# A vision-tower block on eight cores: the first norm's root on 96x3 columns, three reorderings, and one product less

## The chip, the cores and the metric

The kernel runs on all 8 cores of one Trainium2 chip, each with 8 of the 64 images; the cores don't talk to each other. The metric is the device time in microseconds (us) of the slowest core. Everything is 32-bit floating point.

## The reference

For each image of 36 tokens by 256 features (a core has 8 x 36 = 288 tokens):

```
h = patches @ W_proj.T + b_proj + pos_emb
x = (h - mean(h)) / sqrt(var(h) + 1e-5)            # the first norm
q, k, v = x @ Wq.T + bq, x @ Wk.T + bk, x @ Wv.T + bv     # 16 heads of 16
sim = q k^T / 4 / (|temperature| + 0.1)
scores = sum over 5 frequencies f of alpha[head, f] * sin(2 pi sim / f + phi[head, f])
w = sigmoid(scores);  w = w / (sum(w) + 1e-10)
h = h + norm(w v @ Wo.T + bo) * gamma + beta       # the second norm
h = h + ffn((h - mean(h)) / sqrt(var(h) + 1e-5))   # the third norm
ffn: W_exp (256 -> 1024), 10 butterfly stages, gelu, 10 butterfly stages, W_con (1024 -> 256)
```

The butterflies are linear, so each group of ten is folded into its weight matrix: `W_exp` with the up butterfly becomes `w_up`, `W_con` with the down butterfly becomes `w_down`.

## The kernel before, in words

The program is written by hand: each engine has its own list of instructions, and semaphores join them. PSUM has 8 banks. `turn_order` gives every product that needs a bank a name, its bank and its turn on it; a product waits until the bank's former user has been drained (read out), and who reads it waits until it is filled.

**Front.** Six loads bring tokens and `W_proj`; TensorE multiplies (L398), VectorE adds the position (L1058) and subtracts the mean (`hc`, L1064), which TensorE gets by a product with a matrix of 1/256 (L409). ScalarE squares `hc` (L761), TensorE averages the squares with the same matrix (`token_variances`, L424), so that the variance of each token stands on all 128 partitions (128 x 288), ScalarE takes the root (`std`, L767), and VectorE the inverse on 128 x 288 (`rb`, L1073). Queries and keys are projected from the unscaled `hc` (`project`, L459) and scaled by `rb` when they are read out (`scaled`, L1080). Between `hc` and the inverse VectorE grows two sets of butterfly factors, `up_low` and `down_high` (`grow`, five steps each, L1035 and L1145).

**Scores and sine loop.** For each of two groups of 8 heads (`hg`), `scores` (L476, L485) fills two banks. Then ten rounds (5 frequencies x 2 groups) run through four engines: ScalarE, VectorE and GpSimd make parts of an argument `u` (L825, L1173, L988), GpSimd rounds it (L997), VectorE takes the fraction (L1161), ScalarE the sine (L830), and TensorE adds alpha times the sine to sums that stay in PSUM over five rounds (`accumulate`, L502). The sums of group 0 lie in banks 6 and 7, those of group 1 in banks 4 and 5. Bank 6 holds one 288-wide piece and one 72-wide piece, and what no product opened is set to zero by L588 (`zero_rest_of_sums`). `keep_clock` (L582) multiplies zeros.

**Folds.** The fold of the first five butterfly stages runs between these rounds: `fold_up_low` in two halves (L596) and `fold_down` (L608). ScalarE and VectorE read the halves out between their parts of the rounds. `accumulate(5)` opens bank 4, which `("fold", 1, 0)` has used; VectorE reads that out after its seventh fraction. The half-folded weights go to a scratch in DRAM and come back in another layout. All DMAs are issued by SyncE's queue in the order of its list: store of the up half (L361, two), store of the down half (L365, four), up read back (L369, four), down read back (L373, four). The second part of the up fold starts at L628 and needs the up read back; the second part of the down fold is L608's second use, `down_low`.

**Values and after.** `values` (L541, L550) multiplies the weights with the values into two banks per group, `divide` (L1237, L1241, L1245) divides by the sums, TensorE turns the result (L389), ScalarE and VectorE keep it (`oT`), and `out_proj` (L571) multiplies with `Wo`. Then come the second norm, the residual, the hidden products (L645, L652), and the end. The second norm's and the third norm's roots are already taken on 96 x 3; `spread_rstd` (L432) spreads the third one over the partitions by three products with the identity, which VectorE copies (L1035).

## Time and profile before

| | |
|---|---|
| time, median of 2 runs | 93.29 us (91.32 and 95.27) |
| the profiled execution | 88.32 us; span of its slowest core (6) 86.8 us |
| spans of the eight cores | 84.8 to 86.8 us |
| mean granted clock of TensorE | 1.00 on cores 0, 3, 5 and 7; 0.98 on cores 1, 2, 4 and 6 |
| busy on core 6 | TensorE 74.6 us (86%), VectorE 53.0 (61%), ScalarE 44.8 (52%), GpSimd 26.5 (31%) |
| instructions | 880 products, 140 VectorE, 98 ScalarE, 46 GpSimd |
| HBM | 8.46 MB read, 2.40 MB written |

The time of an execution is that of its slowest core and some 1.5 us around its span. All times of rows are counted from the start of the core's own span. "Idle before" is the time for which the engine waited ahead of the instruction, and behind the arrow stands what released it. TensorE does each 32-bit product in two passes, so that 7 products stand as x14.

### The profile page before, as it was taken

The page shows a single profiled execution, that of the slowest core. Times are in us where ns is not written, and L with a number is a line of the kernel's source. Part 1 is how long each engine was busy: PE and PEld are TensorE (multiplying, and loading weights), DVE is VectorE, ACT ScalarE, POOL GpSimd, SP SyncE. Part 2 cuts the span into 40 slices and gives each one's busy share as a digit, 9 for nine tenths or more (in the row PEclk, how much of TensorE's full clock was granted, in tenths as well). Part 3 has the DMA queues.
Part 4 walks back from the last instruction along what each step waited for, and adds up shares of the span by engine and source line. Part 5 has one row for each costly group of instructions (what it writes and reads, how often), then busy time and mean ns, then how long its engine had stood idle before and what let it go on. Part 6 is the DMA issues. An engine that isn't in the chain of part 4 may idle for free.

```text
span 86.8 us, 2591 instructions; the slowest of 8 cores (84.8 to 86.8 us)
## 1 busy us (share of the span) xinstructions
PE 74.6 (86%) x880; PEld 55.8 (64%) x880; DVE 53.0 (61%) x140; ACT 44.8 (52%) x98; POOL 26.5 (31%) x46
## 2 busy tenths in 40 slices
PE   2999888895299969999899999759988999999960
PEld 2986555672296728666488787538976577777730
DVE  4105955689956699999999937526888063223040
ACT  2406930380849898677778770301668497222200
POOL 6920000000036877787888740000300200000000
PEclk9999999999957999999999999999999999999999
DMA  0999999897750000436109789899110000000004
GB/s 0 272 149 272 273 316 336 294 337 276 238 177 0 11 0 8 173 81 208 35 0 234 219 205 224 177 209 181 24 2 1 8 0 0 0 0 0 0 0 136
DMA packets 6527, 11.01 MB, mean 127 GB/s; under 512 B 1716, under 2 KB 4980, under 8 KB 6004
## 3 DMA queue, kind: packets, MB, share of 16 engines
q1 hardware_dynamic: 6516, 10.86, 46.6%
q8 instruction: 7, 0.11, 0.6%
q14 instruction: 4, 0.03, 0.1%
HBM read 8.46 MB, written 2.40 MB: 125 GB/s over the span
## 4 chain that ended last, share of the span: by engine, by line
PE 45%; DMA 17%; SPq 9%; issue 8%; DVE 8%; ACT 6%; POOL 3%; DVEq 0%; ACTq 0%; POOLq 0%
PE bank L645 9%; DMA front<-in_front 9%; PE bank L652 8%; DMA w_exp<-up_scratch 7%; PE bank L502 6%; PE bank L618 4%; SPq L369 4%; SPq L365 3%; SPq L335 3%; PE bank L596 2%; DVE rb L1073 2%; PE bank L476 2%; PE bank L571 2%; PE bank L608 2%; POOL front L997 2%
## 5 line engine op out<-in xcount | busy, mean ns | idle before, releaser
L502 PE MATMUL bank<-front,alpha_diag 128*128 128x288 f32 (+1 forms) x60 | 13.4, 371 | 0.5 <-DVE half_down L1035 0.5
L502 PEld LDWEIGHTS bank<-front,alpha_diag 128*128 128x128 f32 x60 | 9.3, 190 | 3.4 <-issue 1.7
L1161 DVE SCALAR_TENSOR_TENSOR front<-front,u 128x648 f32<-128x648 f32 x10 | 9.7, 967 | 0.2
L997 POOL TENSOR_SCALAR front<-u 128x648 f32<-128x648 f32 x10 | 8.8, 879 | 2.8 <-DVE u L1173 1.2
L645 PE MATMUL bank<-xnT,w_up 128*128 128x288 f32 x32 | 9.0, 412 | 0.7 <-DVE xnT L1122 0.7
L830 ACT ACTIVATE front<-front 128x648 f32<-128x648 f32 x10 | 7.3, 743 | 2.8 <-DVE front L1161 2.8
L652 PE MATMUL bank<-gT,w_down 128*128 128x288 f32 x32 | 8.6, 408 | 0.0
L398 PE MATMUL bank<-front 128*128 128x288 f32 x24 | 7.4, 447 | 0.6 <-DMA front<-in_front 0.5
L645 PEld LDWEIGHTS bank<-xnT,w_up 128*128 128x128 f32 x32 | 5.8, 190 | 2.6 <-issue 1.2
L1134 DVE TENSOR_TENSOR acc<-bank,rb 128x288 f32<-128x288 f32 x8 | 3.5, 455 | 6.5 <-PE bank L645 6.3
L652 PEld LDWEIGHTS bank<-gT,w_down 128*128 128x128 f32 x32 | 6.0, 190 | 1.8 <-issue 0.3
L892 ACT ACTIVATE gT<-acc,hid_bias 128x288 f32<-128x288 f32 x8 | 4.1, 530 | 5.8 <-DVE acc L1134 5.7
L1004 POOL TENSOR_SCALAR x_rest<-xnT 128x256 f32<-128x256 f32 x2 | 0.8, 428 | 19.5 <-DVE xnT L1184 19.5
L398 PEld LDWEIGHTS bank<-front 128*128 128x128 f32 x24 | 4.8, 214 | 2.9 <-issue 1.8
L988 POOL TENSOR_SCALAR u<-s,turns 128x72 f32<-128x72 f32 x10 | 6.0, 602 | 2.0 <-ACT s L808 1.1
L786 ACT ACTIVATE alpha_diag<-small 128x128 f32<-128x128 f32 x15 | 4.5, 388 | 4.0 <-DMA small<-in_small 4.0
L957 POOL TENSOR_TENSOR rstd<-var,half_pow 96x3 f32<-96x3 f32 x2 | 1.7, 851 | 15.2 <-DVE var L1100 15.2
L1173 DVE TENSOR_SCALAR u<-s,turns 128x288 f32<-128x288 f32 x10 | 5.7, 572 | 0.8 <-ACT s L810 0.8
L582 PE MATMUL bank<-zeros 128*128 128x128 f32 x20 | 4.5, 398 | 1.7 <-POOL zeros L1006 1.7
L476 PE MATMUL bank<-qm,kT 32*32 32x72 f32 x128 | 3.1, 259 | 2.8 <-ACT qm L776 2.8
L582 PEld LDWEIGHTS bank<-zeros 128*128 128x128 f32 x20 | 4.2, 302 | 1.9 <-issue 1.7
L825 ACT ACTIVATE u<-s,turns 128x288 f32<-128x288 f32 x10 | 5.2, 525 | 0.1
(130 smaller groups left out, 134.9 us busy)
## 6 DMA issues: line engine op xcount, KB each, us to landing
front<-in_front SPq DMA_DIRECT2D x6, 272.0 KB, 6.0
w_exp<-in_w_exp SPq DMA_DIRECT2D x1, 1028.0 KB, 13.2
up_scratch<-half_up SPq DMA_DIRECT2D x2, 514.0 KB, 4.5
w_exp<-up_scratch SPq DMA_DIRECT2D x4, 257.0 KB, 5.6
w_con<-in_w_con SPq DMA_DIRECT2D x1, 1024.0 KB, 15.8
down_scratch<-half_down SPq DMA_DIRECT2D x4, 256.0 KB, 4.2
w_con<-down_scratch SPq DMA_DIRECT2D x4, 256.0 KB, 7.6
w_attn<-in_wqk SPq DMA_DIRECT2D x1, 512.0 KB, 9.3
```

The lines of the kernel that those rows point to most:

```text
L398: ins = pe.matmul(tiles[ek][:, 0:TOKENS], w_tok[:, k, ek * P:(ek + 1) * P], xT[:, k, :], start=(k == 0), stop=(k == KC - 1))
L476: ins = pe.matmul(out, kT[rows, hg, img * TOK:img * TOK + MAINK], qm[rows, hg, :, img * TOK:(img + 1) * TOK], start=True, stop=True, skip_ ...
L502: ins = pe.matmul(held[hg][PART_BANK[x]][:, PART_AT[x]:PART_AT[x] + width], alpha_diag[:, hg, x * NF + f, :], n[:, c % NBUF, x * MAIN:x * ...
L582: pe.matmul(banks[bank][:, 512 - cols:], zeros[:, 0:P], zeros[:, 0:cols], start=start, stop=True, skip_group_check=True)
L645: ins = pe.matmul(b[:, 0:TOKENS], w_up[:, k, m * P:(m + 1) * P], xnT1[:, k, :], start=(k == 0), stop=(k == EC - 1))
L652: ins = pe.matmul(y_tile(ek), w_down[:, m, ek * P:(ek + 1) * P], gT[:, m, :], start=(m == 0), stop=(m == NB - 1))
L825: act.activation(part(u[:, c % UBUF], 0), part(s[:, hg], 0), ACT.Identity, bias=turns[:, at:at + 1], scale=1.0 / FREQS[f]).then_inc(u_read ...
L830: act.activation(n[:, c % NBUF, :], n[:, c % NBUF, :], ACT.Sin, scale=-SIN_SCALE).then_inc(sin_ready, 1)
L988: pool.tensor_scalar(u[:, c % UBUF, 2 * MAIN:], s[:, hg, 2 * MAIN:], 1.0 / FREQS[f], turns[:, at:at + 1], ALU.mult, ALU.add).then_inc(u_re ...
L997: pool.tensor_scalar(n[:, c % NBUF, :], u[:, c % UBUF, :], 1.0, ROUND, ALU.mult, ALU.add).then_inc(rounded, 1)
L1161: dve.scalar_tensor_tensor(out=n[:, c % NBUF, :], in0=n[:, c % NBUF, :], scalar=ROUND, in1=u[:, c % UBUF, :], op0=ALU.subtract, op1=ALU.su ...
L1173: dve.tensor_scalar(part(u[:, c % UBUF], 1), part(s[:, hg], 1), 1.0 / FREQS[f], turns[:, at:at + 1], ALU.mult, ALU.add).then_inc(u_other_r ...
```

## The change

There are seven edits.

1. **Root on 96x3.** `token_variances` now takes the squares as the stationary operand and one column of the averaging matrix as the moving one, so that the variance of 288 tokens lands as 96 x 3. Root and inverse are taken there, and the inverse is spread by `spread_rstd("rb", 0)` (three products) and copied by VectorE (`keep_root`).
2. The new product `rb` stands between the two halves of the first query projection, and the banks of the projections shift by one turn.
3. **`down_high` to GpSimd.** Its five growing steps leave VectorE and stand on GpSimd ahead of its first use of `x_rest`.
4. `keep_clock` ahead of the projections multiplies 512 columns into bank 6 in place of 128 into bank 7. It thereby sets bank 6 to zero, and `zero_rest_of_sums` goes.
5. **`accumulate(0)`** stands ahead of `fold_up_low(0)`.
6. `values` does all of one bank before the next, and `divide` takes bank by bank for group 0 as well.
7. **SyncE** issues the up read back ahead of the stores of the down half.

```diff
-    front += [("mu",), ("var",), ("k", 0), ("q", 0), ("k", 1), ("q", 1)]
+    front += [("mu",), ("var",), ("k", 0), ("rb",), ("q", 0), ("k", 1), ("q", 1)]
...
+            sp.wait_ge(up_stored, 16 * 2)
+            for g in range(DIAG):
+                sp.dma_start(w_exp[g * SPAN:(g + 1) * SPAN, :, :].rearrange("p b e -> p (b e)"), up_rows[g])\
+                  .then_inc(loaded["up_back"], 16)
             for g in range(DIAG):
                 wait_drained(sp, "fold", 1, g)
             for g in range(DIAG):
                 sp.dma_start(down_rows[g], half_down[g * SPAN:(g + 1) * SPAN, :, :].rearrange("p b e -> p (b e)"))\
                   .then_inc(down_stored, 16)
-            sp.wait_ge(up_stored, 16 * 2)
-            for g in range(DIAG):
-                sp.dma_start(w_exp[g * SPAN:(g + 1) * SPAN, :, :].rearrange("p b e -> p (b e)"), up_rows[g])\
-                  .then_inc(loaded["up_back"], 16)
...
-                    ins = pe.matmul(b[:, 0:TOKENS], averages[:, :], sq[:, k, :], start=(k == 0), stop=(k == EC - 1))
+                    for tt in range(NT):
+                        ins = pe.matmul(b[0:TT, tt:tt + 1], sq[:, k, tt * TT:(tt + 1) * TT], averages[:, 0:1],
+                                        start=(k == 0 and tt == 0), stop=(k == EC - 1), skip_group_check=True)
...
-            keep_clock(1)
+            keep_clock(1, cols=512, bank=BANKS - 2)
             pe.wait_ge(loaded["wqk"], 16)
             project("k", 1, 0, (0,))
             token_variances()
             project("k", 1, 0, (1,))
-            project("q", 0, 0)
+            project("q", 0, 0, (0,))
+            spread_rstd("rb", 0)
+            project("q", 0, 0, (1,))
...
             main_values(1)
+            accumulate(0)
             pe.wait_ge(loaded["w_exp"], 16)
             pe.wait_ge(grow_step["up_low"], HALF)
             fold_up_low(0)
             main_values(2)
-            accumulate(0)
-            zero_rest_of_sums()
...
-                drain(act.activation(std[:, :], b[:, 0:TOKENS], ACT.Sqrt, bias=eps[:, 0:1]), "var")
+                drain(act.activation(std[:, :], b[0:TT, 0:NT], ACT.Sqrt, bias=eps[0:TT, 0:1]), "var")
...
             pool.wait_ge(pool_init, POOL_INIT)
+            for r in range(HALF):
+                grow("down_high", r)
             pool.wait_ge(loaded["small"], 16)
...
-                dve.reciprocal(rb[:, :], std[:, :]).then_inc(rb_ready, 1)
+                dve.reciprocal(rstd[:, 0, :], std[:, :]).then_inc(rstd_ready[0], NT)
+
+            def keep_root():
+                b = wait_filled(dve, "rb")
+                drain(copy(rb[:, :], b[:, 0:TOKENS]), "rb")
...
-            for h in ("up_low", "down_high"):
-                for r in range(HALF):
-                    grow(h, r)
+            for r in range(HALF):
+                grow("up_low", r)
             inverse_deviations()
+            keep_root()
...
-            divide(0, (0, 1))
-            for vp in range(2):
-                divide(1, (vp,))
+            for hg in range(HG):
+                for vp in range(2):
+                    divide(hg, (vp,))
```

In the program that results, TensorE's list between the token means and the second scores was this before (`bank<-hc,w_attn` are the projections, `bank<-sq,averages` the variances):

```order
L582 MATMUL bank<-zeros 128x128
L459 MATMUL bank<-hc,w_attn 128x288
L424 MATMUL bank<-sq,averages 128x288 x2
L459 MATMUL bank<-hc,w_attn 128x288 x7
L476 MATMUL bank<-qm,kT 32x2x36 x32
```

and is this after the change:

```order
L583 MATMUL bank<-zeros 128x512
L460 MATMUL bank<-hc,w_attn 128x288
L424 MATMUL bank<-averages,sq 96x1 x6
L460 MATMUL bank<-hc,w_attn 128x288 x2
L433 MATMUL bank<-small,rstd 128x96 x3
L460 MATMUL bank<-hc,w_attn 128x288 x5
L477 MATMUL bank<-qm,kT 32x2x36 x32
```

The spreading products stand behind two of the seven projections that follow the variances, and five come behind them.

VectorE's list from `hc` to the first scaled projections was this before (`grown_...` are the growing steps, `raw` the scaled projections):

```order
L1064 TENSOR_TENSOR hc<-h,bank 128x288 x2
L1035 COPY grown_up_low<-f_up_low 128x16
L1145 TENSOR_TENSOR grown_up_low<-f_up_low,grown_up_low 128x32
L1145 TENSOR_TENSOR grown_up_low<-f_up_low,grown_up_low 128x64
L1145 TENSOR_TENSOR grown_up_low<-f_up_low,grown_up_low 128x128
L1145 TENSOR_TENSOR grown_up_low<-f_up_low,grown_up_low 128x256
L1035 COPY grown_down_high<-f_down_high 128x16
L1145 TENSOR_TENSOR grown_down_high<-f_down_high,grown_down_high 128x32
L1145 TENSOR_TENSOR grown_down_high<-f_down_high,grown_down_high 128x64
L1145 TENSOR_TENSOR grown_down_high<-f_down_high,grown_down_high 128x128
L1145 TENSOR_TENSOR grown_down_high<-f_down_high,grown_down_high 128x256
L1073 RECIPROCAL rb<-std 128x288
```

and is this after the change:

```order
L1063 TENSOR_TENSOR hc<-h,bank 128x288 x2
L1034 COPY grown_up_low<-f_up_low 128x16
L1148 TENSOR_TENSOR grown_up_low<-f_up_low,grown_up_low 128x32
L1148 TENSOR_TENSOR grown_up_low<-f_up_low,grown_up_low 128x64
L1148 TENSOR_TENSOR grown_up_low<-f_up_low,grown_up_low 128x128
L1148 TENSOR_TENSOR grown_up_low<-f_up_low,grown_up_low 128x256
L1072 RECIPROCAL rstd<-std 96x3
L1034 COPY rb<-bank 128x288
L1083 TENSOR_TENSOR raw<-bank,rb 128x288 x2
```

Five instructions have left VectorE here, the inverse is on 96x3, and one copy has come in; the five steps stand on GpSimd between its memsets and `x_rest`.

SyncE's list of scratch transfers is this after the change (before, the second and third rows stood the other way round):

```order
L360 DMA up_scratch<-half_up 128x4x257 x2
L363 DMA w_exp<-up_scratch 32x2056 x4
L368 DMA down_scratch<-half_down 32x2048 x4
L372 DMA w_con<-down_scratch 32x8x256 x4
L375 DMA hid_scratch<-bias_high 4x32x8
```

The read back of the up half now waits for its two stores before any store of the down half is issued.

## Rows read from the trace of the kernel before

**Rows 1.** Spans and mean granted clock of two cores.

```profile
core 3: 86.4 us, clock 1.000
core 6: 86.8 us, clock 0.980
```

**Rows 2.** Timeline of VectorE, core 6: start, duration, instruction, idle before.

```profile
17.65 0.17 DVE L1035 COPY grown_down_high<-f_down_high 128x16 f32<-128x16 f32 x1
...
19.29 1.94 DVE L1073 RECIPROCAL rb<-std 128x288 f32<-128x288 f32 x1
21.41 0.82 DVE L1080 TENSOR_TENSOR raw<-bank,rb 128x288 f32<-128x288 f32 x2 [0.17 <-DVE rb L1073]
```

**Rows 3.** Timeline of TensorE, core 6, variances to scores.

```profile
16.04 1.18 PE L424 MATMUL bank<-sq,averages 128*128 128x288 f32 x4
...
23.37 1.91 PE L476 MATMUL bank<-qm,kT 32*32 32x72 f32 x64 [2.75 <-ACT qm L776]
```

**Rows 4.** Timeline of ScalarE, core 6: the root.

```profile
17.32 0.50 ACT L767 ACTIVATE std<-bank,eps 128x288 f32<-128x288 f32 x1 [1.09 <-PE bank L424]
```

**Rows 5.** Groups of core 6 by form: busy, mean ns of one, idle before.

```profile
L1241 DVE RECIPROCAL rden<-den 100x16 f32<-100x16 f32 x4 | 0.9, 238 | 0.2
```

**Rows 6.** Timeline of core 6: the third norm's spreading and its first user.

```profile
68.99 0.91 PE L432 MATMUL bank<-small,rstd 96*128 96x96 f32 x6
...
70.01 0.46 DVE L1035 COPY rb<-bank 128x288 f32<-128x288 f32 x1 [3.01 <-PE bank L432]
70.64 0.46 DVE L1134 TENSOR_TENSOR acc<-bank,rb 128x288 f32<-128x288 f32 x1 [0.17 <-DVE rb L1035]
```

**Rows 7.** Timeline of GpSimd, core 6: growing of a like set of factors.

```profile
48.72 2.23 POOL L968 TENSOR_TENSOR grown_down_low<-f_down_low,grown_down_low 128x32 f32<-128x32 f32 x4
```

**Rows 8.** Timeline of core 5: GpSimd and VectorE in the sine loop.

```profile
36.51 0.32 POOL L988 TENSOR_SCALAR u<-s,turns 128x72 f32<-128x72 f32 x1
...
39.29 0.73 POOL L997 TENSOR_SCALAR front<-u 128x648 f32<-128x648 f32 x1
40.11 0.97 POOL L988 TENSOR_SCALAR u<-s,turns 128x72 f32<-128x72 f32 x1
...
40.12 0.85 DVE L1161 SCALAR_TENSOR_TENSOR front<-front,u 128x648 f32<-128x648 f32 x1 [0.75 <-POOL front L997]
```

**Rows 9.** Stretch of core 6: busy time of five engines, TensorE's granted clock, DMA.

```profile
23.40:25.80 2.40, 2.40 (x92) 2.20 (x96) 1.57 (x5) 1.09 (x3) 0.82 (x2) 0.56 0.68 236
```

**Rows 10.** Timeline of TensorE, core 5: scores, first fold, sums of group 1.

```profile
22.87 1.20 PE L476 MATMUL bank<-qm,kT 32*32 32x72 f32 x64 [2.76 <-ACT qm L776]
...
29.97 0.94 PE L596 MATMUL bank<-w_exp,grown_up_low 32*32 32x257 f32 x32 [1.20 <-ACT s L810]
...
42.10 3.82 PE L502 MATMUL bank<-front,alpha_diag 128*128 128x288 f32 x18 [0.95 <-DVE half_down L1035]
```

**Rows 11.** Timeline of TensorE, core 6: sums of group 1; second up fold; second down fold.

```profile
43.42 3.82 PE L502 MATMUL bank<-front,alpha_diag 128*128 128x288 f32 x18 [0.45 <-DVE half_down L1035]
...
57.66 0.62 PE L628 MATMUL bank<-diag_up,w_exp 128*1 128x128 f32 x16 [0.96 <-DMA w_exp<-up_scratch]
...
67.57 1.49 PE L608 MATMUL bank<-w_con,grown_down_low 32*32 32x256 f32 x64
```

**Rows 12.** Timeline of VectorE, core 6: the last turned values.

```profile
56.80 0.46 DVE L1035 COPY oT<-bank 128x288 f32<-128x288 f32 x1 [1.06 <-PE bank L389]
```

**Rows 13.** Core 3, line 628: what TensorE waited for, us, times.

```profile
  DMA w_exp<-up_scratch: 0.3, 1
```

**Rows 14.** Core 6, line 361: durations ns, first and last start; then landing.

```profile
L361 SPq DMA_DIRECT2D up_scratch<-half_up x2: 377/385/393, 34.8 to 38.8; - x2
...
DMA to landing us min/median/max: 4.3/4.5/4.7
```

**Rows 15.** Timeline of SyncE's queue, core 6: the scratch transfers.

```profile
47.65 3.62 SPq L369 DMA_DIRECT2D w_exp<-up_scratch  x4
51.98 1.80 SPq L373 DMA_DIRECT2D w_con<-down_scratch  x4
```

More of the change, by code:

```diff
@@ L222, in build @@
         hc_ready = sem("hc_ready")
-        rb_ready = sem("rb_ready")
         sq_ready = sem("sq_ready")
@@ L503, in accumulate @@
                                     alpha_diag[:, hg, x * NF + f, :], n[:, c % NBUF, x * MAIN:x * MAIN + width],
-                                    start=(f == 0 and x < 2), stop=(f == NF - 1), skip_group_check=True)
+                                    start=(f == 0 and x < 2 and (hg, x) != (0, 0)), stop=(f == NF - 1),
+                                    skip_group_check=True)
                 ins.then_inc(acc_done, 1)
@@ L536, in values @@
                 out = [open_turn(pe, "val", hg, vp) for vp in range(2)]
-                for img in range(IMGS):
-                    vp, c, sl = img // 4, img // 2 % 2, img % 2
-                    for par in range(2):
-                        c0 = (c * 2 + par) * 4 * VW
-                        pe.matmul(out[vp][SLOT * sl:SLOT * sl + TOK, c0:c0 + 4 * VW],
-                                  acc[:, hg, ACC_AT[par] + img * TOK:ACC_AT[par] + (img + 1) * TOK],
-                                  v_main[:, img, 2 * hg + par, :], start=(c == 0 and par == 0), stop=False,
-                                  skip_group_check=True)
-                for c in range(2):
-                    for vp in range(2):
+                for vp in range(2):
+                    for img in range(4 * vp, 4 * vp + 4):
+                        c, sl = img // 2 % 2, img % 2
+                        for par in range(2):
+                            c0 = (c * 2 + par) * 4 * VW
+                            pe.matmul(out[vp][SLOT * sl:SLOT * sl + TOK, c0:c0 + 4 * VW],
+                                      acc[:, hg, ACC_AT[par] + img * TOK:ACC_AT[par] + (img + 1) * TOK],
+                                      v_main[:, img, 2 * hg + par, :], start=(c == 0 and par == 0), stop=False,
+                                      skip_group_check=True)
+                    for c in range(2):
                         for sl in range(2):
@@ L583, in keep_clock @@
                               skip_group_check=True)
-            def zero_rest_of_sums():
-                free = held[0][0][:, ACC_AT[1]:]
-                pe.matmul(free, zeros[:, 0:P], zeros[:, 0:512 - ACC_AT[1]], start=False, stop=True, skip_group_check=True)
             def fold_up_low(r):
@@ L1341, in _ @@
             grow_matrices()
-            divide(0, (0, 1))
-            for vp in range(2):
-                divide(1, (vp,))
+            for hg in range(HG):
+                for vp in range(2):
+                    divide(hg, (vp,))
             drain_turned()
```

9 lines of the change are left out of this document (4 added, 5 removed).

## The prediction, made before the changed kernel was run

> **What bounds the kernel now.** The spans come first [rows 1]: core 6 is the slowest at 86.8 us, core 3 follows at 86.4 us. The two are slow for different reasons. On core 3 the granted clock was full throughout, on core 6 its mean was 0.98, and its first scores came behind 2.75 us in which TensorE had no work [rows 3]; in the stretch from 23.40 us its granted clock was 0.56, so most of it at the lower of the two levels, 1.2 GHz [rows 9]. The reader is to see in the chain of waits that the time before these scores is VectorE's: the growing steps, then an inverse on 128x288 of 1.94 us, then the scaled projections at 21.41 us [rows 2]. Next comes the sine loop. TensorE looks nearly full there, but on core 5 it stands still for 1.20 us ahead of the first fold and for 0.95 us ahead of the sixth sum, and the latter wait ends with a copy that stands behind the seventh fraction in VectorE's list [rows 10]. VectorE in turn waits there for GpSimd [rows 8]. Then TensorE works from the sixth sum to the end of the values without a gap, and last it waits for the up read back, 0.96 us on core 6 [rows 11] and 0.3 us on core 3 [rows 13]. Behind this it is TensorE's work that sets the end, and the change touches nothing of it.
>
> **The root, the inverse and the growing steps (edits 1 to 3).** These go together, since they stand on one path. I count on core 6.
>
> Variances: before, they began at 16.04 us and the root at 17.32 us [rows 3, 4]. Now there are six products with one moving column each. No row has this form. From below they cost next to nothing, some 1.0 us less than before. From above, a pass that spreads or turns 96 columns takes 0.91/6 = 0.15 us [rows 6], and twelve of them 1.8 us, 0.6 us more than the 1.18 us. The row's last pass holds the pipeline's tail, so I take the middle: no change, root at about 17.35 us. The root on 96x3 costs at least a small instruction's 0.2 us and at most the old 0.50 us [rows 4]; it is done at 17.6 us.
>
> VectorE: `down_high` began there at 17.65 us and lasted to 19.29 us, 1.64 us [rows 2]. So `up_low` ends at 17.6 us, just when the root is there. The inverse on 96x3 costs at most the 0.24 us of one on 100x16 [rows 5]. It is ready at 17.9 us.
>
> TensorE: behind the variances, done near 17.1 us, come two projections of some 0.5 us each, so that the three spreading products start at 18.15 us. They don't wait for the inverse, which has 0.25 us to spare. From the first of such products to VectorE's copy it took 70.01-68.99 = 1.02 us and from the copy to its first user 0.63 us [rows 6]. The first scaled projection so starts at 18.15+1.02+0.63 = 19.8 us in place of 21.41 us: **1.6 us** earlier. The four projections that follow end near 21.3 us, 0.6 us later than before, and the scores, which followed the first scaled projection by 23.37-21.41 = 1.96 us [rows 2, 3], want to start at 21.8 us. The longer `keep_clock` costs nothing: it fills time in which TensorE waited for `hc`.
>
> GpSimd: the four larger growing steps take 2.23 us there [rows 7]. Its own next work, `x_rest`, waits for tokens scaled by `rb`, so GpSimd's time is covered. But the factors were there when VectorE took them at 17.65 us [rows 2], and their load is issued second behind that of `up_low`; so I count on these steps running beside `up_low` on VectorE. In the sine loop one small GpSimd instruction takes 0.32 us alone and 0.97 us where it starts together with a fraction on VectorE, which reads two tensors of SBUF, and neither the fraction nor the rounding (0.73 us) overlaps with the other [rows 8]. So the cost on VectorE is between nothing and all of GpSimd's steps, some 2.4 us. The nearest row is the growing of `down_low`, which ran beside VectorE's growing of the matrices in 2.23 us [rows 7] and so wasn't tripled by it; by this I take a value near the low end, 0.45 us of delay, of which 0.25 us is spare: **minus 0.2 us**. The GPSIMD Engine Reference of the Trainium skill (Specifications) says that GpSimd shares its SBUF interfaces with VectorE and contends with VectorE instructions that have two SBUF inputs; the growing steps have two. By that rule alone every step would be serial and the gain of this part near zero; the sum above doesn't use it, and the last rival below has its price from rows.
>
> Together the scores start **1.4 us** earlier.
>
> **The clock at the scores.** TensorE's idle time ahead of them falls from 2.75 us to about 0.7 us. On half of the cores (those with a mean of 0.98 in the table) the clock fell there. What it cost: from the scores to the sixth sum it took 43.42-23.37 = 20.05 us on core 6 [rows 3, 11] and 42.10-22.87 = 19.23 us on core 5, whose scores ran at the full level (1.20 us against 1.91 us) [rows 10]. So **0.8 us** for core 6, nothing for core 3.
>
> **The sums ahead of the fold, the product that goes (edits 4, 5).** On core 5 TensorE uses the 1.20 us in which it waited for the fold's banks for a sum that takes about 1.4 us, and loses 0.35 us of zeros. It gets ahead by about 1.0 us. But the sixth sum waits for VectorE's copy [rows 10], and the rounds are set by GpSimd and VectorE that take turns: 0.32+0.73+0.85 = 1.90 us a round [rows 8]. Nothing in the change shortens a round. TensorE's lead turns into a longer wait, 2.0 us in place of 0.95 us. **0 us.** ScalarE's readings of the first fold come up to 0.5 us later and those of the second 1 us earlier; both are covered by its waits.
>
> **Values and division (edit 6).** TensorE's order after the values is fixed: turn group 0, `out_proj(0)`, turn group 1. It didn't wait for VectorE's divisions there. What ends last before the second up fold is the copy of the turned values at 56.80+0.46 = 57.26 us [rows 12]. Earlier divisions change none of this: **0 us**, and if the new order of products shares the array worse, at most some tenths lost.
>
> **The read back (edit 7).** Before, it was issued at 47.65 us, behind four stores [rows 15]. The two up stores are issued by 38.8 us and land in 4.7 us at most [rows 14], so now it can start at 43.5 us less the shift, 4 us earlier relative to the rest. The wait for it goes. What is late next is the copy of `oT`: `out_proj(1)`, which followed the bias fold, starts at about 57.4 us in place of 58.2 us. So **0.8 us** on core 6 and 0.15 us on core 3, where TensorE waited 0.3 us. What is queued behind the moved wait on SyncE are the down stores and the down read back. The four issues took 3.62 us; the down read back, issued from 51.98 us, is needed at 67.57 us [rows 11, 15]. Even 3.6 us later it is covered.
>
> **Sum.** Core 6: 86.8-1.4-0.8-0.8 = 83.8 us. Core 3: 86.4-1.4-0.15 = 84.85 us, and it becomes the slowest. The slowest core so gains 86.8-84.8 = 2.0 us. Against the profiled execution's own 88.32 us that is 86.3 us, a gain of 2.3%. The two timed runs lie above that execution, at 91.32 and 95.27 us, median 93.29 us. Less 2.0 us, the lower one gives 89.3 us and the median 91.3 us. I name the middle of these two, **90.3 us**.
>
> **The rivals.**
>
> *The shift is smaller.* GpSimd's steps hold VectorE for 1 us, or the twelve small passes cost their upper bound. The gain of the slowest core is then 1.0 to 1.5 us: 86.8 to 87.3 us on the scale of the profiled execution, 91.0 us on the one named. For it speaks that the factors land just when VectorE begins; against it that the whole overlap is short. Chance 0.18, within 2%.
>
> *The clock falls in the new gap.* TensorE stands still for about 2.0 us ahead of the sixth sum. At 2.75 us the clock fell on four cores of eight, at 1.20 us on none. If it falls on the slowest core, the dense work behind the gap pays: at least 1.1 us, what 2.40 us at a clock of 0.56 lose [rows 9], and I take 1.5 us, since that fall began before or ended after this stretch. The gain shrinks to some 0.5 us, 91.8 us. Chance 0.12, within 2%.
>
> *The lead gets through.* If the copy that the sixth sum waits for comes earlier too, because VectorE's copies of the second up fold wait less, the 1.0 us of TensorE's lead counts in part, and cores whose clock had fallen show it: a gain of 3 us, 89.3 us. Against it speaks the round's length. Chance 0.12, faster.
>
> *Slower: GpSimd's growing holds VectorE up.* One place, the stretch before the inverse. If each step on GpSimd stretches as the small instruction did, from 0.32 to 0.97 us [rows 8], 2.4 us become up to 7 us, and `up_low` on VectorE, whose steps alternate with them, ends near 22 us, behind 7 us of them counted from 15 us. The scores then start 22-19.5 = 2.5 us later than before at worst and, with the read back's gain set off, the kernel takes some 1 to 2 us more, 88.32+1.8 = 90.1 us on the scale of the profiled execution, 94.1 us on the one named. It decides from the point at which `up_low` ends later than 17.6+0.25+1.6 = 19.5 us. Against it: GpSimd's steps in rows had their usual size beside VectorE's. Chance 0.05, of which 0.04 past 2%.
>
> That an edit doesn't do what it says can be ruled out for the lists shown; only the gap's wait for the read back may persist if the transfers are slowed by the down stores beside them, which would take back up to 0.8 us on some cores and nothing on core 3. It is in the forecast's own spread.
>
> **How the numbers follow.** The forecast case has 0.53, and its own spread (a gain of 1.6 to 2.8 us) reaches below 2% in about one part of eight; 2% of 88.3 us is 1.8 us, about what a measurement of this kernel can tell from no change. Faster: 0.46+0.12 = 0.58. Within 2%: 0.07+0.18+0.12+0.01 = 0.38. Slower: 0.04. The range goes from the profiled execution's scale with the larger gain, 86.0 us, to the median's with the smallest, 92.8 us. It is wide because the timed runs themselves are 4 us apart; on one scale it would be 3 us.
>
> **What would show it.** In the changed profile the first scaled projection should start 1.4 us sooner behind `hc` than it did, the inverse on 96x3 should take under 0.25 us, the growing on VectorE should end within half a microsecond of where it did, no core should have a lower clock at the scores, TensorE's wait ahead of the sixth sum should be near 2 us, and no wait for the read back should remain. The prediction is wrong if VectorE's growing steps come out twice as long, if the distance from the scores to the sixth sum falls well under 19.2 us, or if a clock below 1.0 shows behind that gap.

## The result, and the profile after

The changed kernel took 93.58 us in the median of 11 runs (90.86 to 98.81 us), the kernel before 91.09 us in 10 (88.72 to 95.27 us). The ratio is **1.031 [1.025, 1.037]**: slower by 3%, where 90.3 us and a gain of 2% had been forecast. Ratios here leave out the runs that the machine disturbed; where too few were left, a run is told by its cores and its median alone.

The profiled execution took 93.58 us. Its spans and granted clocks, by core:

```profile
core 1: 86.3 us, clock 1.000
core 2: 92.0 us, clock 0.944
core 3: 88.0 us, clock 0.981
core 5: 89.9 us, clock 0.962
```

Core 1 alone kept the full level throughout and is the one to read first. It stands against core 5 of the kernel before, whose clock was full too: 84.8 us. So even a core at the full clock is 1.5 us slower, and the slowest by 5.2 us (before, 86.8 us, [rows 1]).

**The front did what was forecast.** VectorE on core 1 (start, duration in us, engine, line, operation, tiles, shape, count, [idle before <- what ended it]):

```profile
16.54 1.10 DVE L1148 TENSOR_TENSOR grown_up_low<-f_up_low,grown_up_low 128x128 f32<-128x128 f32 x2 [0.51 <-DVE grown_up_low L1148]
17.56 0.16 DVE L1072 RECIPROCAL rstd<-std 96x3 f32<-96x3 f32 x1
18.85 0.46 DVE L1034 COPY rb<-bank 128x288 f32<-128x288 f32 x1 [1.13 <-PE bank L433]
19.49 0.82 DVE L1083 TENSOR_TENSOR raw<-bank,rb 128x288 f32<-128x288 f32 x2 [0.17 <-DVE rb L1034]
```

The inverse takes 0.16 us in place of 1.94 us [rows 2], and the first scaled projection starts at 19.49 us. Now TensorE on the same core, in the same columns:

```profile
15.59 1.12 PE L424 MATMUL bank<-averages,sq 128*96 128x1 f32 x12
17.87 0.88 PE L433 MATMUL bank<-small,rstd 96*128 96x96 f32 x6
21.45 1.20 PE L477 MATMUL bank<-qm,kT 32*32 32x72 f32 x64 [0.25 <-issue]
23.54 0.83 PE L531 MATMUL bank<-w_attn,x_rest 128*64 128x256 f32 x5
26.51 1.51 PE L531 MATMUL bank<-w_attn,x_rest 128*64 128x256 f32 x11 [2.14 <-issue]
...
42.68 3.82 PE L503 MATMUL bank<-front,alpha_diag 128*128 128x288 f32 x18 [1.52 <-DVE half_down L1034]
...
49.26 0.70 PE L544 MATMUL bank<-v_main,acc 128*36 128x68 f32 x16
49.88 0.66 PE L552 MATMUL bank<-v_rest,acc 32*36 32x136 f32 x8
...
57.21 0.62 PE L624 MATMUL bank<-diag_up,w_exp 128*1 128x128 f32 x16
57.99 1.51 PE L572 MATMUL bank<-w_attn,oT 128*96 128x256 f32 x6 [0.17 <-DVE oT L1034]
```

The scores start 8.41 us behind the token means, before it was 9.88 us on every core. On the eight cores they come 1.2 to 1.7 us earlier, and nowhere does the clock fall there. But then TensorE stops in the middle of the `x_rest` products for 2.14 us that no semaphore explains (`<-issue`). `x_rest` itself was complete, since GpSimd wrote it here:

```profile
22.44 0.84 POOL L1001 TENSOR_SCALAR x_rest<-xnT 128x256 f32<-128x256 f32 x2 [5.08 <-DVE xnT L1187]
```

From here on I count passes, as the rows do, two to a product. All eight cores have this stall, always behind the fifth pass: 1.86, 2.14, 3.23, 0.49, 1.86, 3.23, 2.14 and 2.41 us on cores 0 to 7. Before, the same products ran through; on core 5:

```profile
24.96 1.95 PE L529 MATMUL bank<-w_attn,x_rest 128*64 128x256 f32 x16
```

**What TensorE waits for.** The list of DMA queues has a kind that isn't the program's, here on core 1 of the changed kernel (packets, MB, share of the 16 engines):

```profile
q8 instruction: 7, 0.11, 0.6%
```

Seven packets of 16 KB, of the kind "instruction". On core 1 the first of them starts at 24.0 us, 2.6 us behind the scores, and takes 1.1 us, while the last loads of the front leave the queues at 25.4 us; TensorE goes on at 26.5 us. On the eight cores this packet ends between 24.7 and 27.0 us, and TensorE goes on 1.27 to 1.56 us behind its end each time. So I read q8 as the fetch of TensorE's instructions. The Runtime: NRT & Kernel Launch page of the Trainium skill (Instruction fetch mechanics) says that each sequencer fetches its own instructions by a DMA queue in 16 KiB blocks of 256 instructions, and that crossing a boundary is mostly hidden. The packet's size agrees with the first, and so does the distance of two such stalls, 123 passes and as many weight loads (shown below, with the read back first); the second fails here by 0.49 to 3.23 us.

**The clock.** Where the new gap is long, the clock falls behind it. Core 2, TensorE:

```profile
28.30 2.83 PE L531 MATMUL bank<-w_attn,x_rest 128*64 128x256 f32 x11 [3.23 <-issue]
31.05 2.14 PE L477 MATMUL bank<-qm,kT 32*32 32x72 f32 x64
...
46.73 5.50 PE L503 MATMUL bank<-front,alpha_diag 128*128 128x288 f32 x18 [1.97 <-DVE half_down L1034]
```

The eleven passes take 2.83 us in place of 1.51 us, the scores 2.14 us in place of 1.20 us, and after a second gap the 18 passes of sums take 5.50 us in place of 3.82 us. The windows view of core 5 says the same as granted clock (window, its length, busy us and count of PE, PEld, DVE, ACT, POOL, then PEclk, DMA share, GB/s):

```profile
28.40:31.00 2.60, 2.60 (x67) 1.88 (x64) 0.00 (x0) 0.00 (x0) 0.00 (x0) 0.50 0.02 6
42.70:44.60 1.90, 0.00 (x0) 0.02 (x1) 1.75 (x4) 1.90 (x4) 1.82 (x3) 1.00 0.00 0
44.60:50.10 5.50, 5.49 (x20) 4.25 (x21) 5.43 (x8) 3.70 (x6) 4.77 (x12) 0.69 0.72 170
```

0.50 is the lower level, 1.2 GHz. The clock fell in the `x_rest` stretch on cores 0, 2, 5 and 6 and behind the sixth sum's gap (1.5 to 2.0 us, before 0.95 us or less) on 2, 3, 4, 5 and 7.

**The back.** On core 1 the read back is now issued at 44.13 us, ahead of the down stores, and the wait for it is gone on all cores:

```profile
44.13 1.71 SPq L363 DMA_DIRECT2D w_exp<-up_scratch  x4
46.09 3.44 SPq L368 DMA_DIRECT2D down_scratch<-half_down  x4
```

The bias fold starts 3.10 us behind the values on six cores, before it was 3.44 to 4.48 us. But the values themselves take 4.85 us where they took 3.55 us. One of the two groups of heads looked like this before, on core 5; the pair of lines from 49.26 us above is half a group:

```profile
48.68 1.17 PE L541 MATMUL bank<-v_main,acc 128*36 128x68 f32 x32
49.78 0.67 PE L550 MATMUL bank<-v_rest,acc 32*36 32x136 f32 x16
```

**The account of core 1 against core 5 before**, from token means to the end: means to scores -1.47 us; scores to values 27.81 - 25.81 = +2.00 us; values +1.30 us; values to bias fold 3.10 - 3.61 = -0.51 us; bias fold to the end +0.13 us. Together +1.45 us; the token means begin 0.05 us later (13.04 us against 12.99 us), which makes the 1.5 us between the spans.

### The profile page after: what moved, and what is told of

It is laid out like the page before. It is cut to its first block, busy times and chain, and to the rows that moved or that the text cites. A ratio compares the mean times of both kernels' runs of the same rounds, so it can differ in the third digit from the quotient of the medians.

```text
span 92.0 us, 2619 instructions; the slowest of 8 cores (86.3 to 92.0 us)
## 1 busy us (share of the span) xinstructions
PE 79.7 (87%) x892; PEld 58.5 (64%) x892; DVE 51.8 (56%) x136; ACT 44.6 (49%) x98; POOL 28.6 (31%) x51
## 4 chain that ended last, share of the span: by engine, by line
PE 59%; issue 12%; DVE 12%; DMA 8%; SPq 2%; POOL 2%; DVEq 1%; ACT 0%; POOLq 0%; ACTq 0%
PE bank L641 9%; PE bank L503 9%; DMA front<-in_front 8%; PE bank L648 8%; PE bank L531 4%; PE bank L614 4%; PE bank L477 4%; DVE u L1176 4%; PE bank L572 3%; PE bank L544 3%; PE bank L460 3%; PE bank L552 3%; PE bank L397 2%; SPq L334 2%; PE bank L388 2%
## 5 line engine op out<-in xcount | busy, mean ns | idle before, releaser
L503 PE MATMUL bank<-front,alpha_diag 128*128 128x288 f32 (+1 forms) x60 | 15.1, 404 | 2.0 <-DVE half_down L1034 2.0
L503 PEld LDWEIGHTS bank<-front,alpha_diag 128*128 128x128 f32 x60 | 10.5, 211 | 5.4 <-issue 3.2
L583 PE MATMUL bank<-zeros 128*128 128x128 f32 (+1 forms) x20 | 5.2, 430 | 1.7 <-POOL zeros L1003 1.7
L531 PE MATMUL bank<-w_attn,x_rest 128*64 128x256 f32 x16 | 3.7, 566 | 3.2 <-issue 3.2
```

What stands on the lines that cost most here:

```text
L503: ins = pe.matmul(held[hg][PART_BANK[x]][:, PART_AT[x]:PART_AT[x] + width], alpha_diag[:, hg, x * NF + f, :], n[:, c % NBUF, x * MAIN:x * ...
L531: ins = pe.matmul(b[SLOT * vp:SLOT * vp + SLOT, quad * E:(quad + 1) * E], keys, w_attn[:, 2, k, :], start=(quad == 0 and k == 0), stop=(k ...
L583: pe.matmul(banks[bank][:, 512 - cols:], zeros[:, 0:P], zeros[:, 0:cols], start=start, stop=True, skip_group_check=True)
```

## The experiments

Three costs stand against the gains of the front and the read back: the stall, the values, the gap ahead of the sixth sum. First each edit by itself, on the kernel before; then each undone or covered, on the changed one.

### The front alone (edits 1 to 4)

```diff
-        std = sb("std", P, TOKENS)
+        std = sb("std", TT, NT)
-            project("q", 0, 0)
+            project("q", 0, 0, (0,))
+            spread_rstd("rb", 0)
+            project("q", 0, 0, (1,))
```

> The kernel before with the front's edits alone: root and inverse on 96x3, the spreading products, down_high on GpSimd, the longer keep_clock. Theory F (the fetch of TensorE's next instructions is asked for when the first scores begin, and starts only when the front's loads have left the rings, at about 24 to 26 us): the scores begin 1.4 to 1.6 us earlier, TensorE stalls 0.5 to 3 us in the products with x_rest, and the first fold begins no earlier than before; time within 1% of before, or up to 2% slower where the clock falls at the stall. Rival (the stall comes from the length of TensorE's program, which grew by the order of sums and values): no stall above 0.5 us, and the time falls by 1.5 us or more.

Measured: 92.40 us in the median of 4 runs (90.91 to 92.79 us) against 90.11 us, somewhat more than the 2% that were expected at most. The scores start 8.16 to 8.45 us behind the means, and every core has the stall. On its slowest core:

```profile
22.73 0.83 PE L531 MATMUL bank<-w_attn,x_rest 128*64 128x256 f32 x5
28.45 2.83 PE L531 MATMUL bank<-w_attn,x_rest 128*64 128x256 f32 x11 [4.88 <-issue]
```

So the front alone brings the stall (1.3 to 4.9 us), with nothing of edits 5 to 7 in it. On that core the front loads left the queues only at 28.2 us and the fetch started at 26.0 us.

### The sum ahead of the first fold alone (edit 5)

```diff
             main_values(1)
+            accumulate(0)
+            zero_rest_of_sums()
             pe.wait_ge(loaded["w_exp"], 16)
             ...
             main_values(2)
-            accumulate(0)
-            zero_rest_of_sums()
```

> The kernel before with one edit: the first sum and its zeros ahead of the first fold. By the prediction: TensorE's wait ahead of the sixth sum grows from 0.95 to about 2.0 us and the distance from the scores to the values keeps 25.8 us; time within 0.3 us of before if the granted clock stays full. Theory C (a gap of 1.8 us or more ahead of the sixth sum lets the clock fall on some cores): on about half of the cores the granted clock falls behind it, the next eighteen passes take 5.5 us in place of 3.8 us, and the time rises by 1 us or more.

Measured: 89.84 us, ratio 1.004 [0.998, 1.010]. The wait ahead of the sixth sum grows to 1.77 to 2.25 us. Cores 0 and 1, TensorE:

```profile
43.12 5.37 PE L502 MATMUL bank<-front,alpha_diag 128*128 128x288 f32 x18 [2.19 <-DVE half_down L1035]
```

```profile
43.34 3.82 PE L502 MATMUL bank<-front,alpha_diag 128*128 128x288 f32 x18 [1.77 <-DVE half_down L1035]
```

On five cores of eight the clock falls at this gap, and they reach the values 27.65 to 28.86 us behind the scores; the other three do so after 26.0 to 26.8 us. Part of that comes back at the read back, for which TensorE no longer waits there. The edit gives nothing and makes this place fragile.

### The order of the values alone (edit 6)

```diff
-                for img in range(IMGS):
-                    vp, c, sl = img // 4, img // 2 % 2, img % 2
+                for vp in range(2):
+                    for img in range(4 * vp, 4 * vp + 4):
                     ...
-                for c in range(2):
-                    for vp in range(2):
+                    for c in range(2):
```

(Without the split division.)

> The kernel before with one edit, the new order of the values' products (bank by bank). Theory V: the values take 4.85 us in place of 3.5 us; the wait for the up read back behind them (0.3 to 1.3 us) covers a part, and the time rises by 0.5 to 1.0 us. Rival (VectorE's divisions hold the banks): VectorE still divides group 0's banks together here, and the products keep 3.5 us.

Measured: 89.45 us, ratio 1.000 [0.995, 1.006]. Core 1, TensorE:

```profile
50.58 0.70 PE L542 MATMUL bank<-v_main,acc 128*36 128x68 f32 x16
51.21 0.66 PE L550 MATMUL bank<-v_rest,acc 32*36 32x136 f32 x8
...
58.72 0.62 PE L627 MATMUL bank<-diag_up,w_exp 128*1 128x128 f32 x16
```

The values take 4.86 us, 1.3 us more: eight passes of the rest products take 0.66 us, where sixteen took 0.67 us, and 16 of the main ones 0.70 us, where 32 took 1.17 us. Most of the loss lies with the rest products, since the main ones keep their order. `rest_place` puts the images of one bank into two of the four bands of 32 rows, so that the old order, which alternated the banks, had all four bands at work, and the new one has two at a time. Whether it is the bands or the banks no run tells apart. The wait for the read back is gone here, and it covers the loss in part: from the values to the bias fold it takes 7.95 to 8.14 us, where it took 7.00 to 8.03 us, nothing more on the core that had waited longest and 0.8 to 1.0 us more on six others. In the time of the slowest core no loss shows, against the 0.5 to 1.0 us expected. So edit 6 eats the very slack that edit 7 is to win.

### The order of the values restored in the changed kernel, and the load of `w_con` held back

```diff
-            load("w_con", w_con[:, :, :], t["w_con"])
             load("bv", row_bv[:, :], t["rows"][1].partition_broadcast(P))
+            sp.wait_ge(frac_ready, 1)
+            load("w_con", w_con[:, :, :], t["w_con"])
```

The first kernel undoes edit 6's order and keeps the split division, the second holds back `w_con` and the four small loads behind it until the first fraction, the third does both.

> The changed kernel with the order of the values' products as it was before (image by image over both banks); the division stays bank by bank. Theory V (the new order lets fewer products run beside each other in the array): on core 1 of the changed kernel the values took 54.11-49.26 = 4.85 us, on core 6 of the one before 53.46-49.99 = 3.5 us, so they go back to 3.5 us and the time falls by 1.3 us against the changed kernel, to some 1.5% above the kernel before. Rival (the values are only longer because VectorE's divisions hold the banks): they stay near 4.8 us and the time stays at 3% above.

> The changed kernel, but the load of w_con and the four small loads behind it are issued only after the first fraction (about 27 us), and the load of bv ahead of it. Theory F (TensorE stands still in the products with x_rest because the fetch of its next instructions lies behind the front's loads in the DMA rings, 0.5 to 3.2 us on the eight cores): the fetch comes earlier than 24 us, the stall of these products is gone on all cores, and the time falls by 2 us or more against the changed kernel. Rival P (the fetch is asked for when TensorE's program gets near it and takes as long whatever is in the rings): the stall stays at 0.5 to 3 us and the time is within 0.5 us of the changed kernel's.

> Both of the two edits before. Theories V and F: their gains add, 3.3 us against the changed kernel, which is about 0.5 us faster than the kernel before. With V alone it is like the first of these runs, with F alone like the second.

Measured, against 90.45 us: 92.20 us with ratio 1.029 [1.018, 1.041]; 91.36 us in the median of 4; 90.42 us with ratio 1.012 [1.005, 1.018]. With the old order and the split division the values take 4.15 us, since TensorE now waits for VectorE; core 1 of the first kernel:

```profile
54.07 0.67 PE L552 MATMUL bank<-v_rest,acc 32*36 32x136 f32 x16
55.42 0.54 PE L388 MATMUL bank<-small,ao 100*128 100x100 f32 x4 [0.69 <-DVE ao L1249]
```

So both theories hold in part. The 1.3 us expected of the first kernel don't show (1.029, where the changed kernel had 1.031); its cores stall for 0.77 to 4.06 us in the `x_rest` products. The second lies 1.0% above the kernel before by the medians, where the changed one lay 2.7% above it, less of a gain than the 2 us expected. The third is 1.2% slower than the kernel before and was to be 0.5 us faster.

With `w_con` held back the first fetch starts at 22.0 to 24.0 us, 0.9 to 1.1 us behind the scores on every core of the second kernel and up to 1.5 us behind them in the third, and the stall shrinks to 0.22 to 0.77 us. But the third fetch now falls into the load that was moved and starts at 32.5 to 35.6 us. Core 1 of the second kernel:

```profile
24.84 1.51 PE L532 MATMUL bank<-w_attn,x_rest 128*64 128x256 f32 x11 [0.49 <-issue]
...
36.04 0.68 PE L593 MATMUL bank<-w_exp,grown_up_low 32*32 32x257 f32 x20 [2.29 <-issue]
```

The stall isn't gone, it has moved with the load: up to 2.9 us at 35 to 38 us, and the clock falls there on four cores of the second kernel. TensorE's list is the changed kernel's, only SyncE's differs: so the stall hangs on what the loads occupy, and the rival, that the new products or GpSimd's `x_rest` hold TensorE up there by themselves, falls.

### The read back first alone (edit 7), and with the copies exchanged

```diff
+            sp.wait_ge(up_stored, 16 * 2)
+            for g in range(DIAG):
+                sp.dma_start(w_exp[...], up_rows[g])
             for g in range(DIAG):
                 wait_drained(sp, "fold", 1, g)
```

In the second kernel ScalarE also reads out groups 0 and 2 of the down fold (before, 1 and 2), and VectorE group 1 behind its seventh fraction; so the bank that the sixth sum needs is freed by ScalarE. The third kernel is the second again, run beside others.

> The kernel before with the read back of the up half ahead of the stores of the down half, alone. Expected by the step of the prediction: TensorE's wait for it (0.3 to 1.3 us) goes, the copy of the turned values takes its place, and the time falls by 0.2 to 0.8 us, about 0.5%. Rival: the reversed transfers run beside the down stores and the wait stays; no change.

> As the run before it, and ScalarE reads out the down fold's first and third bank where it read the second and third, VectorE the second where it read the first. Theory G (the wait ahead of the sixth sum, 0.95 us, is for VectorE's copy of bank 4, which stands behind the seventh fraction): with ScalarE's copy two rounds earlier the wait goes and everything behind moves by up to 0.9 us; time 1% below the run before it. Rival R (the sines set the pace as well): the wait moves to a later sum and nothing is gained.

> The kernel before with the read back first and the exchanged copies, once more, beside the two others on the same chip: 2 to 3% below the kernel before, as at first.

Measured: 87.65 us, ratio **0.981 [0.972, 0.991]**; with the copies 87.52 us, 0.977 [0.967, 0.987], and again 87.83 us, 0.979 [0.967, 0.991]. The bias fold starts 3.1 to 3.5 us behind the values and no core waits for the read back. The exchange of copies takes the gap ahead of the sixth sum away on nearly all cores, but its two ratios don't part it from edit 7 alone, and the further 1% that was expected of it isn't shown.

These kernels have TensorE's old list up to the second scores, and on five of their 24 cores, all at the full clock there, the first fetch came so late (2.3 to 2.8 us behind the scores) that TensorE stopped for 0.59 to 0.87 us, always behind the second pass of the second scores. Core 5 of the first, TensorE:

```profile
26.66 0.31 PE L476 MATMUL bank<-qm,kT 32*32 32x72 f32 x2
27.57 1.20 PE L476 MATMUL bank<-qm,kT 32*32 32x72 f32 x62 [0.60 <-issue]
...
31.51 0.68 PE L596 MATMUL bank<-w_exp,grown_up_low 32*32 32x257 f32 x19 [0.70 <-issue]
```

Between these two stalls lie 123 passes and 123 weight loads. So a late fetch can hold up the old front too; it then stops TensorE 13 passes later in its list than in the changed kernel.

### Front and read back together, with the copies, and the loads moved

The first kernel has edits 1 to 4 and 7 and the exchanged copies, the loads as before; the sum, the values and their division (edits 5 and 6) stand as before the change. In the second the loads from `w_con` on also wait for the third fraction. In the third `w_con` is split:

```diff
+            for i in range(2):
+                sp.wait_ge(*((xT_ready, 1), (frac_ready, 1))[i])
+                load("w_con", w_con[:, 4 * i:4 * i + 4, :], t["w_con"][:, 4 * i:4 * i + 4, :])
+            sp.wait_ge(frac_ready, 3)
             for h in ("up_high", "down_low"):
```

> The same without any change of the loads. Theory F: the first fetch waits for the loads again and starts at 23.5 to 26 us, the products with x_rest stall for 1 to 4 us, and the time is that of the kernel before or 1% above, 2 to 3% above the split loads.

> The front's edits, the read back first, the exchanged copies, and the load of w_con and the four behind it held until the third fraction (about 31 us), so that none of the three fetches between 21 and 32 us meets a large load. Theory F: no stall above 0.8 us in the products with x_rest, none of 1.7 us or more in the second fold, and the time falls by 2 us against the kernel before (2%). Rival (the hold makes w_con itself late): TensorE waits for w_con ahead of the down fold, about 1 to 2 us, and the time is within 1% of before.

> As the run with the front's edits, the read back first, the exchanged copies and the held loads, but w_con comes in two loads of 0.5 MB, one issued with the first scaled tokens (about 22 us), one with the first fraction (about 26 us), so that each passes between two fetches (they started at 22.5, 26.4 and 30.4 us in the run before it); the four small loads wait for the third fraction. Theory F: the fetches keep to 22.5, 26.5 and 30.5 us, the stall in the products with x_rest stays at 0.5 us, w_con is there at 30 us, and the time is 1 us below the kernel before with the read back first and the exchanged copies, 3% below the kernel before. Rival (any further load delays a fetch): a stall of 1 us or more shows at the fold, and nothing is gained.

Measured: 91.71 us, ratio 1.027 [1.011, 1.043]; 89.47 us, 0.998 [0.990, 1.006]; 89.26 us in the median of 4 (86.83 to 90.92 us). The first stands beside 0.977 and 0.979 (87.52 and 87.83 us) for the same without edits 1 to 4: with the loads as they were, the front takes away the back's gain and more. How much more is uncertain: by the ratios it is nearly 5%, but only one execution of the six (91.16 us) enters the ratio of 1.027. The cores of the first stall for 1.0 to 3.2 us, and on five the clock falls there. In the second the stall is 0.49 to 1.04 us, but six cores wait 1.3 to 2.5 us for the late `w_con`, and five wait 0.7 to 2.8 us for the read back. In the third all cores reach the values 25.5 to 26.1 us behind the scores, and the fetch meets the next transfers instead: six cores start it at 50.7 us or later, beside the read back and the down stores. Core 0:

```profile
24.80 1.51 PE L534 MATMUL bank<-w_attn,x_rest 128*64 128x256 f32 x11 [0.49 <-issue]
53.28 1.53 PE L576 MATMUL bank<-w_attn,oT 128*96 128x256 f32 x6 [1.95 <-issue]
```

Cores 1 and 7 fetched at 47.6 and 48.1 us and don't have this second stall; their spans are 83.0 and 82.7 us.

### The down stores held too, and the split load alone

```diff
             for g in range(DIAG):
                 wait_drained(sp, "fold", 1, g)
+            sp.wait_ge(den_ready, 1)
```

The first kernel is the last one with the down stores behind the first denominators, the second the changed kernel with nothing but the split load.

> The split run with one more edit: the stores of the down half wait until VectorE has begun to divide the first values (about 50 us). In the split run the fetch asked for as the values begin started at 47.6 to 54.1 us, behind the read back and these stores, and TensorE stalled for 1.4 to 2.7 us ahead of the first output projection on six cores; the two cores without it had spans of 82.7 and 83.0 us. Theory F: this fetch starts by 50 us, the stall is below 0.8 us, spans are 83 to 85 us, and the time is 4% below the kernel before. Rival (the read back alone fills the rings until 50 us): the stall stays. Second risk: the down read back comes late and TensorE waits for it ahead of the last fold.

> The changed kernel whole, with w_con in two loads between the fetches as in the split run and nothing else. Theory F gives the first stall's share of the loss: the products with x_rest stall for 0.5 to 1.0 us on all cores, the scores-to-values distance is 26 to 27 us, cores whose gap ahead of the sixth sum is above 2 us still lose the clock, and the values still take 4.85 us; time 2% below the changed kernel, about 1% above the kernel before. Rival (the other edits carry the loss): time stays 3% above the kernel before.

Measured: the first 87.98 us, ratio **0.974 [0.966, 0.983]**. The fifth fetch starts at 47.5 to 49.8 us and the stall ahead of `out_proj` is gone. Its cores:

```profile
core 0: 84.4 us, clock 0.999
core 1: 83.7 us, clock 1.000
core 3: 85.5 us, clock 1.000
core 7: 83.3 us, clock 1.000
```

What is late next is the read back again, 0.42 to 1.77 us on four cores; core 0:

```profile
55.53 0.62 PE L629 MATMUL bank<-diag_up,w_exp 128*1 128x128 f32 x16 [1.32 <-DMA w_exp<-up_scratch]
```

The second took 87.92, 88.94 and three times 95 to 96 us, so its time says little. Its profiled execution, of 87.92 us, shows the mechanism: first fetches at 22.3 to 23.4 us, stalls of 0.49 to 0.77 us in place of 0.49 to 3.23 us, values 26.2 to 26.5 us behind the scores on seven cores in place of 27.8 to 32.8 us, and spans of 84.8 to 86.4 us with edits 5 and 6 still in. The clock falls at the sixth sum's gap on one core. Core 1:

```profile
25.60 1.51 PE L534 MATMUL bank<-w_attn,x_rest 128*64 128x256 f32 x11 [0.77 <-issue]
```

## Why the prediction was wrong, by its own steps

**Variances, root, inverse, growing: right.** Scores 1.4 us earlier were forecast, it was 1.2 to 1.7 us. The variances took 1.12 us (1.18 us before, no change forecast), the inverse 0.16 us (under 0.25 us), the first scaled projection came 1.9 us sooner on core 1 than on core 6 before, which began 0.45 us later, so about 1.5 us (1.6 us forecast). The rival with GpSimd's growing fell: its four larger steps took 2.23 us, and VectorE's last two steps beside them 1.10 us, where they took 0.82 us on core 6 before.

**The clock at the scores: right for that place.** It no longer falls there. But the 0.8 us for core 6 was credited as if nothing behind it could make it fall, and it fell at the next gap.

**The step that failed: "together the scores start 1.4 us earlier" was carried to the end as 1.4 us.** The sum asked what follows the scores only of waits on semaphores. What followed was the stall of 0.49 to 3.23 us, and on core 1 the way from the scores to the values grew by 2.00 us, more than the scores had gained. Two things shrank the margin of the fetch. The scores moved 1.4 us ahead, while the packet did not: it starts at 23.5 to 25.9 us as before (23.7 to 25.6 us), when the loads of the front are nearly through, which end at 25.0 to 25.9 us. And the change adds fourteen passes ahead of this place (eight for the variances, six for the spreading), each with its weight load, so the last instruction of the block in hand comes sooner in the work, behind the fifth `x_rest` pass in place of the second of the second scores, where TensorE stopped in the kernels with the old front (13 passes). By the rows of core 5 before, that is the eleven last of 16 passes in 1.95 us and two of the scores, an estimate of some 1.4 us. That the place moved is shown; what it costs is this estimate, and no run has it alone. It would explain why even a fetch that starts 1.0 us behind the scores leaves a stall of 0.49 us now, while three cores of the kernel before at the full clock (0, 3 and 5) had such a fetch and no stall.

That a stall of this size comes with the front and hangs on the loads is shown: by the front alone (92.40 us), by the front added to the back's edits (91.71 us against 87.52 and 87.83 us), and by the loads moved (at most 0.77 us of stall in place of up to 3.23 us). That it is the instruction fetch that hangs on them is read from the times of the q8 packets, which moved with the stalls in every kernel.

**Edit 5: the wait was right, its price wrong.** 2.0 us was forecast for the gap, it is 1.5 to 2.0 us in the changed kernel and up to 2.25 us alone. The rival that the clock falls behind it had a chance of 0.12, and a clock below 1.0 there was one of the prediction's own signs of being wrong; it happened on five cores of eight, in the changed kernel and alone, and cost 5.50 - 3.82 = 1.7 us (1.5 us taken).

**Edit 6: mis-sized.** Priced at zero, "at most some tenths lost", it is +1.3 us of products. That VectorE's earlier division buys nothing was right. With the read back's wait in place no loss shows in the time (ratio 1.000); with edit 7 in the same change it had to. I costed the two as if each stood alone.

**Edit 7: right, and larger than said.** The wait is gone on every core, what is late next is `oT` (0.17 us), as written. By itself it gives 1.9%, some 1.7 us of 90 us, where 0.15 us was counted for the slowest core's successor and 0.8 us for core 6. The forecast let core 3 set the end, which waited 0.3 us; in the same execution core 0 waited 1.33 us, and with edit 5 alone a core waited 2.06 us, so that this wait differs more between cores than the sum allowed. Values to bias fold take 6.6 to 6.9 us with edit 7 alone and took 7.0 to 8.0 us, which is 0.4 to 1.4 us; what the rest of the 1.7 us is stays open.

**The slower side.** It had 0.04, all of it on GpSimd's growing. Slower came by three others together. The fetch wasn't named at all; the clock behind the gap and the sharing of the array were, each small enough to stay within 2%, and their sum wasn't formed.

What stays open: why TensorE goes on only some 1.4 us after the packet's end; at which point of the program a block is asked for; whether the last kernel (0.974) is better than the simple one (0.979), as their intervals overlap. Both beat the two kernels.

## What to carry to other kernels

A stage that is moved ahead must be followed until the gain reaches the end, and what it meets includes transfers that no semaphore shows: look at the times of the instruction fetches beside the bulk loads, and keep the rings free for them where TensorE's list is long. Edits that are free because a wait covers them are to be priced again once another edit removes that wait. Here the smallest edit, four transfers issued ahead of four others, was worth more than the rest together.

## What was not expected of the hardware

- TensorE's instruction fetch shares the transfer engines with the program's loads. With free rings its first packet starts 1.0 us after the scores do (22.3 to 24.0 us with `w_con` held back); with the front's loads in flight it came 1.0 to 5.4 us after them. The next packets follow some 4 us apart (22.4, 26.3, 30.2 us on core 0 with `w_con` split), at least 3.3 us in the kernel before, and behind a late one its successors were late too; whether by the fetch itself or by TensorE's standstill is not shown. The DMA: Bandwidth & Descriptors page of the Trainium skill (Queues, rings and completion order) says that each DMA engine takes the queues that have work in turn, packet by packet. By that the fetch should start soon after it is asked for; counted from the scores it started 1.2 to 2.8 us later than with free rings on seven cores of the changed kernel. When it was asked for, no row shows.
- The clock fell behind gaps of 2.07 to 2.25 us on five cores and not behind 1.77, 1.90 and 2.02 us with edit 5 alone, but in the changed kernel behind 1.79 to 1.97 us on five, and not behind 1.91 us on core 0. So the length of the gap alone doesn't decide it.
- The rest products of one bank alone took 0.66 us for 8 passes, those that alternated over two banks 0.67 us for 16. In the old order they lay in four bands of 32 rows, in the new one in two at a time.
